# The experts' stage of a decoder kernel: tokens sorted by expert and gathered in tiles, in place of every expert for every token

### What is the reference?

```python
def _L0_ffn_ref(x, Wr, br, W1, b1, W2, b2):
    import jax, jax.numpy as jnp
    import numpy as np
    B, T, D, E, K = (2, 512, 256, 8, 2)
    H = 2 * D
    logits = jnp.einsum('btd,de->bte', x, Wr) + br
    topv, topi = jax.lax.top_k(logits, K)
    sel_mask = jax.nn.one_hot(topi, E, dtype=logits.dtype).sum(-2) > 0
    neg_inf = jnp.finfo(logits.dtype).min
    gates = jax.nn.softmax(jnp.where(sel_mask, logits, neg_inf), axis=-1)
    h = jax.nn.relu(jnp.einsum('btd,edh->bteh', x, W1) + b1)
    out = jnp.einsum('bte,bteh,ehd->btd', gates, h, W2)
    out = out + jnp.einsum('bte,ed->btd', gates, b2)
    return out
...
x = _layernorm(x + _L0_attn_ref(x, ...), axis=-1)
x = _layernorm(x + _L0_xattn_ref(x, ctx_1024, ...), axis=-1)
x = _layernorm(x + _L0_ffn_ref(x, L0_ffn_Wr, L0_ffn_br, L0_ffn_W1, L0_ffn_b1, L0_ffn_W2, L0_ffn_b2), axis=-1)
x = _layernorm(x + _L1_attn_ref(x, ...), axis=-1)
x = _layernorm(x + _L1_xattn_ref(x, ctx_1024, ...), axis=-1)
x = _layernorm(x + _L1_ffn_ref(x, ...), axis=-1)
```

### What does the change do?

The stage runs straight through, without a loop over bodies. It first routes all 2048 tokens at once: two choices per token give 4096 places, which are sorted by expert and padded to whole tiles, at most J = 39 tiles of 128 places with one expert each. The token numbers of every tile and the place of every choice are computed with counts by matmul and comparisons on VectorE, and go to integer tables. The tokens' rows are stored to HBM; then for each tile GpSimd gathers 128 rows by index, TensorE turns them, VectorE copies the expert's W1 (its index read into a register) to one of two buffers, and "h", ReLU and "o" run for that expert alone; VectorE adds b2 and SP stores the tile's rows to HBM. When all tiles are stored, GpSimd gathers for each of 16 tiles of tokens the two result rows of every token (32 gathers), VectorE adds them scaled by the gates to x, and each group of four tiles is normalised. b2 is loaded broadcast over the partitions.

```diff
-def stage_moe(nc, shared, w):
+def stage_moe(nc, shared, w, rows, expert_rows):
...
+    J = T * TOP_K + E - 1
+    JW = J + 1
+    RING, YRING = 8, 4
+    WHOLE = 12582912.0
+    I32 = mybir.dt.int32
...
+        ps = Psum(shared, 0, None, True)
+        for b in range(NB):
+            for c in range(KC):
+                ps.fill(("xt", b, c), 2 * (b % 2) + c)
+        ps.fill("route", 6)
+        ps.fill("before", 7)
+        ps.fill("source", 6)
+        for j in range(J):
+            ps.fill(("tr", j), j % 2)
+            ps.fill(("h", j), 2 + j % 2)
+            ps.fill(("o", j), 4 + j % 2)
+        ps.finish(shared, 1)
...
+        @block.sync
+        def _(sp):
+            sp.dma_start(rows.rearrange("(t p) d -> p t d", p=P), x_all[:]).then_inc(rows_saved, 16)
+            for j in range(J):
+                sp.wait_ge(y_ready, j + 1)
+                sp.dma_start(expert_rows[j * P:(j + 1) * P, :], y[:, j % YRING, :]).then_inc(y_saved[j % YRING], 16)
...
+            def turn(j):
+                key = ("tr", j)
+                pe.wait_ge(landed[j % RING], (j // RING + 1) * 16)
+                wait_empty(pe, key)
+                for c in range(KC):
+                    mm = nc.tensor.transpose(ps.ap(key)[:, c * P:(c + 1) * P], got[:, j % RING, c * P:(c + 1) * P], ident[:])
+                mm.then_inc(ps.sem_filled(key), 1)
 
+            for b in range(NB):
+                for c in range(KC):
+                    key = ("xt", b, c)
+                    wait_empty(pe, key)
+                    for t in range(TB):
+                        mm = nc.tensor.transpose(ps.ap(key)[:, t * P:(t + 1) * P],
+                                                 x_all[:, b * TB + t, c * P:(c + 1) * P], ident[:])
+                    mm.then_inc(ps.sem_filled(key), 1)
+                if b:
+                    route(b - 1)
+            route(NB - 1)
+            pe.wait_ge(sel_ready, 1)
+            wait_empty(pe, "before")
+            out = ps.ap("before")[:, 0:(T + 1) * E].rearrange("p (t e) -> p t e", e=E)
+            nc.tensor.matmul(out, earlier[:], sel[:], start=True, stop=False, skip_group_check=True)
+            for t in range(T):
+                mm = nc.tensor.matmul(out[:, t + 1:, :], ones[:], sel[:, t:t + 1, :].broadcast_to([P, T - t, E]),
+                                      start=False, stop=t == T - 1, skip_group_check=True)
+            mm.then_inc(ps.sem_filled("before"), 1)
+            wait_empty(pe, "source")
+            for i in range(TOP_K * T):
+                if i % 8 == 0:
+                    pe.wait_ge(row_ready, i // 8 + 1)
+                mm = nc.tensor.matmul(ps.ap("source")[:, 0:JW], is_row[:, i // 8 % 2, i % 8, :], is_tile[:, i, :],
+                                      start=i == 0, stop=i == TOP_K * T - 1)
+                if i % 8 == 7:
+                    mm.then_inc(ps.sem_filled("source") if i == TOP_K * T - 1 else slots_ready, 1)
+            pe.wait_ge(experts_ready, 1)
+            turn(0)
+            for j in range(J + 1):
+                if j + 1 < J:
+                    turn(j + 1)
+                if j < J:
+                    key = ("h", j)
+                    pe.wait_ge(W1_ready, j + 1)
+                    wait_drained(pe, ("tr", j))
+                    wait_empty(pe, key)
+                    for ch in range(HC):
                         for c in range(KC):
+                            mm = nc.tensor.matmul(ps.ap(key)[:, ch * P:(ch + 1) * P],
+                                                  W1[:, j % 2, c, ch * P:(ch + 1) * P],
+                                                  gotT[:, j % 2, c * P:(c + 1) * P], start=c == 0, stop=c == KC - 1)
+                    mm.then_inc(ps.sem_filled(key), 1)
+                if j:
+                    key = ("o", j - 1)
+                    e = nc.tensor.value_load(expert_int[0:1, j - 1:j], min_val=0, max_val=E - 1)
+                    wait_drained(pe, ("h", j - 1))
+                    wait_empty(pe, key)
+                    for c in range(HC):
+                        mm = nc.tensor.matmul(
+                            ps.ap(key)[:, 0:D], hT[:, (j - 1) % 2, c * P:(c + 1) * P],
+                            w["W2"][:, bass.ds(e, 1), c, :].rearrange("p e m -> p (e m)"),
+                            start=c == 0, stop=c == HC - 1)
+                    mm.then_inc(ps.sem_filled(key), 1)
 
         @block.scalar
         def _(act):
+            for b in range(NB):
+                for c in range(KC):
+                    key = ("xt", b, c)
+                    wait_filled(act, key)
+                    nc.scalar.copy(xT[:, b % 2, c, :], ps.ap(key)).then_inc(ps.sem_drained(key), 1)
+            act.wait_ge(experts_ready, 1)
+            for j in range(J + 1):
+                if j < J:
+                    key = ("tr", j)
+                    if j >= 2:
+                        wait_filled(act, ("h", j - 2))
+                    wait_filled(act, key)
+                    nc.scalar.copy(gotT[:, j % 2, :], ps.ap(key)[:, 0:KC * P]).then_inc(ps.sem_drained(key), 1)
+                if j == 1:
+                    act.wait_ge(score_ready, 1)
+                    nc.scalar.activation(gates[:, 1, :], score[:, 1, :], ACT.Exp).then_inc(exp_ready, 1)
+                if j:
+                    key = ("h", j - 1)
+                    e = nc.scalar.value_load(expert_int[0:1, j - 1:j], min_val=0, max_val=E - 1)
+                    if j >= 3:
+                        wait_filled(act, ("o", j - 3))
+                    wait_filled(act, key)
+                    for c in range(HC):
+                        ins = nc.scalar.activation(hT[:, (j - 1) % 2, c * P:(c + 1) * P],
+                                                   ps.ap(key)[:, c * P:(c + 1) * P], ACT.Relu,
+                                                   bias=w["b1"][:, bass.ds(e, 1), c])
+                    ins.then_inc(ps.sem_drained(key), 1)

         @block.vector
         def _(dve):
...
+            def copy_W1(j):
+                e = nc.vector.value_load(expert_int[0:1, j:j + 1], min_val=0, max_val=E - 1)
+                nc.vector.tensor_copy(W1[:, j % 2], w["W1"][:, bass.ds(e, 1)].rearrange("p e c m -> p (e c) m")
+                                      ).then_inc(W1_ready, 1)
...
+            nc.vector.tensor_tensor(above[:], other, mine, ALU.is_gt)
+            chained(nc.vector.tensor_tensor(equal[:], other, mine, ALU.is_equal))
+            before = w["before"][:].unsqueeze(1).broadcast_to([P, T, E, E])
+            chained(nc.vector.tensor_tensor(equal[:], equal[:], before, ALU.mult))
+            chained(nc.vector.tensor_tensor(above[:], above[:], equal[:], ALU.add))
+            chained(nc.vector.tensor_reduce(rank[:], above[:], AX.X, ALU.add))
+            nc.vector.tensor_scalar(sel[:, 0:T, :], rank[:], TOP_K - 0.5, None, ALU.is_lt).then_inc(sel_ready, 1)
+            dve.wait_ge(sel_ready, 1)
...
+            chained(nc.vector.tensor_scalar(tiles_up[:], ps.ap("before")[:, T * E:(T + 1) * E], 1.0 / P,
+                                            (P / 2 - 0.5) / P, ALU.mult, ALU.add))
+            chained(nc.vector.tensor_scalar(tiles_up[:], tiles_up[:], WHOLE, None, ALU.add))
+            chained(nc.vector.tensor_scalar(tiles[:], tiles_up[:], -WHOLE, None, ALU.add))
+            chained(nc.vector.tensor_tensor(ahead[:], w["before"][:], tiles[:].unsqueeze(1).broadcast_to([P, E, E]),
+                                            ALU.mult))
+            chained(nc.vector.tensor_reduce(first[:], ahead[:], AX.X, ALU.add))
...
+            for i in range(TOP_K * T // 8):
+                if i >= 2:
+                    dve.wait_ge(slots_ready, i - 1)
+                nc.vector.tensor_tensor(is_row[:, i % 2], row_of[:, 8 * i:8 * i + 8].unsqueeze(2).broadcast_to(
+                    [P, 8, P]), cols[:].unsqueeze(1).broadcast_to([P, 8, P]), ALU.is_equal).then_inc(row_ready, 1)
+            wait_filled(dve, "source")
+            nc.vector.tensor_copy(source_int[:], ps.ap("source")[:, 0:JW]).then_inc(ps.sem_drained("source"), 1)
+            chained(nc.vector.tensor_copy(slot_int[:], slot_of[:]))
+            dve.wait_ge(exp_ready, 1)
+            chained(nc.vector.tensor_scalar(total[:], gates[:, 1, :], 1.0, None, ALU.add))
+            chained(nc.vector.reciprocal(gates[:, 0, :], total[:]))
+            chained(nc.vector.tensor_tensor(gates[:, 1, :], gates[:, 1, :], gates[:, 0, :], ALU.mult))
+            for j in range(2):
+                copy_W1(j)
+            for j in range(J):
+                if j + 2 < J:
+                    wait_filled(dve, ("h", j))
+                    copy_W1(j + 2)
+                key = ("o", j)
+                e = nc.vector.value_load(expert_int[0:1, j:j + 1], min_val=0, max_val=E - 1)
+                if j >= YRING:
+                    dve.wait_ge(y_saved[j % YRING], 16 * (j // YRING))
+                wait_filled(dve, key)
+                nc.vector.tensor_tensor(y[:, j % YRING, :], ps.ap(key)[:, 0:D],
```

(248 more changed lines are left out.)

87 lines of the change are left out of this document (4 added, 83 removed).

### Where does the old version spend its time?

The page is one execution under the profiler, slowest core; times in us unless marked ns, Lnnn a source line. Parts: engine busy times, 40 slices in busy tenths (PEclk is TensorE's granted clock), DMA queues, the critical chain, the costliest instruction groups (busy, mean ns, idle before and its releaser), DMA issues. The chain is left out here.

```text
span 4528.4 us, 86857 instructions
## 1 busy us (share of the span) xinstructions
PE 4319.2 (95%) x31280; PEld 2741.0 (61%) x31280; DVE 2929.5 (65%) x10319; ACT 2628.3 (58%) x6816; POOL 1169.0 (26%) x733
## 2 busy tenths in 40 slices
PE   8989998899998799999999999999999999999994
PEld 5556665566666466666666666666666666666663
DVE  3532222777778687777777777777777777777762
ACT  2222222666667476666666666666666666666661
POOL 1100000000000343333333333333333333333320
PEclk9999999999999899999999999999999999999997
DMA  4000001000000100111001110111011100111001
GB/s 166 21 1 0 0 0 54 1 2 18 15 18 2 55 20 20 49 27 31 25 16 48 35 28 20 49 29 34 20 49 28 31 25 19 44 42 27 15 15 40
DMA packets 82598, 128.90 MB, mean 28 GB/s; under 512 B 16028, under 2 KB 50832, under 8 KB 81808
## 3 DMA queue, kind: packets, MB, share of 16 engines
q1 hardware_dynamic: 82192, 123.55, 9.6%
HBM read 69.01 MB, written 4.19 MB: 16 GB/s over the span
## 5 line engine op out<-in xcount | busy, mean ns | idle before, releaser
L465 PE MATMUL psum<-f_wqkv,f_xsT 128*128 128x512 f32 x2304 | 1076.9, 595 | 3.6 <-ACT f_raw L612 2.0
L834 POOL TENSOR_TENSOR f_raw<-f_rot 128x512 f32<-128x512 f32 x384 | 488.7, 1273 | 1746.2 <-DVE f_rot L692 1746.2
L626 ACT ACTIVATE f_prob<-f_prob,f_nb,f_rq 128x128 f32<-128x128 f32 x1536 | 740.4, 488 | 20.2 <-DVE f_nb L740 19.3
L732 DVE CUSTOM_DVE_ANT_0 f_prob<-psum,f_band 128x128 f32<-128x128 f32 x1536 | 353.8, 286 | 418.0 <-PE psum L496 416.7
L465 PEld LDWEIGHTS psum<-f_wqkv,f_xsT 128*128 128x128 f32 x2304 | 401.1, 191 | 322.2 <-issue 318.3
L839 POOL TENSOR_TENSOR f_rn<-f_ss,f_half_pow 128x32 f32<-128x32 f32 x96 | 522.2, 5439 | 11.1
L562 PE MATMUL psum<-f_xnT,f_w 128*128 128x512 f32 x960 | 437.6, 595 | 1.8 <-ACT f_xnT L647 1.1
L592 ACT COPY f_pT<-psum 128x512 f32<-128x512 f32 x192 | 111.7, 582 | 478.9 <-PE psum L445 478.8
L610 ACT ACTIVATE f_sq<-psum 128x512 f32<-128x512 f32 x384 | 229.5, 598 | 259.0 <-PE psum L465 258.9
L755 DVE TENSOR_SCALAR f_prob<-f_prob,f_rs 128x128 f32<-128x128 f32 x1536 | 350.1, 291 | 13.8 <-DVE f_rs L749 0.3
L546 PE MATMUL psum<-f_wo,f_oT 128*128 128x256 f32 x1536 | 351.0, 381 | 5.8 <-ACT f_oT L640 2.2
(11 more groups left out here) (211 smaller groups left out, 7932.3 us busy)
## 6 DMA issues: line engine op xcount, KB each, us to landing
f_v_near<-f_v SPq DMA_DIRECT2D x168, 256.0 KB, 3.6
f_wqkv<-in_Wqkv SPq DMA_DIRECT2D x36, 512.0 KB, 5.7
w_moe_W<-in_L_ffn_W SPq DMA_DIRECT2D x2, 4096.0 KB
f_w<-in_W SPq DMA_DIRECT2D x12, 640.0 KB
f_wo<-in_Wo SPq DMA_DIRECT2D x6, 1024.0 KB, 6.4
f_xs<-x_all SPq DMA_DIRECT2D x24, 254.0 KB
h_mask_int<-in_mask_BxSxS_ik SPq DMA_DIRECT2D x16, 256.0 KB, 2.5
f_w<-in_W SPq DMA_DIRECT2D x6, 682.0 KB
```

The costliest lines, as they stand in the source:

```text
L465: mm = nc.tensor.matmul(ps.ap(step), xsT[:, c, t * P:(t + 1) * P], wqkv[:, c, i * HALF:(i + 1) * HALF], start=c == 0, stop=c == KC - 1)
L626: ex = nc.scalar.activation(pr, pr, ACT.Exp, bias=nb[:, t % 2, h:h + 1], scale=rq8[:, t, h:h + 1], accum_out=sums[:, t % 2, h:h + 1])
L732: red = nc.vector.tensor_tensor_reduce(prob[:, (4 * n + 2 * j + i) % 16, :], ps.ap(key)[:, j * P:(j + 1) * P], band[:, min(t, 1), :], 1.0, ...
L834: nc.gpsimd.tensor_tensor(raw[:, (4 * t + i) % 8, :], rot[:, n % 2, 0, :], rot[:, n % 2, 1, :], ALU.add).then_inc(rope_done, 1)
```

### What were the times without the change?

| what | value |
|---|---|
| time, median of 3 (lowest to highest) | 4533.4 us (4530.3 to 4535.44) |
| profiled execution: its own time, its span | 4530.23 us, 4528.4 us |
| TensorE busy, of the span | 4319.2 us (95%) |
| VectorE busy | 2929.5 us (65%) |
| ScalarE busy | 2628.3 us (58%) |
| GpSimd busy | 1169.0 us (26%) |
| mean granted TensorE clock | 0.986 |

### What was predicted before the run?

The prediction took TensorE to set the experts' stage's length until another engine takes over: 60 + 195 + 70 = 325 us in place of 482, a gain of 157 us, so 4376 us; 80% range 4290 to 4470 us.

### What happened to the run time?

The kernel now needs 4.5% less time.

The changed kernel takes 4331.1 us (median of 4, 4325.2 to 4334.2) against 4531.9 us before: ratio 0.9554, 95% interval 0.9541 to 0.9567, a gain of about 201 us. The forecast was 4376 us, a gain of 157 us.

What follows compares the result with a forecast made beforehand.

Steps and rivals of the forecast that it cites:

- TensorE's price of a tile: Experts' loop: "o" four products of 0.23 us, "h" and two transposes 1.6 us; 2.5 us per tile, 99 us for 39.
- Five us for a tile: Experts' loop: 5 us allowed per tile, 195 us, for register loads, W1 copy, b2 and gathers beyond TensorE's 2.5 us.
- The 1.2 us put for it: Experts' loop: VectorE's copy of 1024 elements of W1, about 1.2 us by 426 ns for 256 elements.
- The head: Serial part before the loop: transposes, four routes, some thirty VectorE operations, counting matmuls and first gather; 60 us.
- the tail: Behind the loop, TensorE without work: last store lands, 32 gathers, a last LayerNorm; 70 us.
- The forecast's routes: Serial part before the loop: four routes of up to 3.6 us each.
- the 2 us allowed: Behind the loop: 32 gathers of result rows at an allowed 2 us each.
- The rival: Register loads and gathers make a tile 10 us, a final gather 3 us; about 4603 us; chance of slower 0.06.

### Why was the prediction right in direction and 45 us short in size?

**Main cause: TensorE works on 39 pairs of a tile and an expert in place of 128, and it paces both kernels.** A pair is two groups of products, "h" and "o". Before, a pair took 3.44 us, start to start, with TensorE busy for 470.5 of the stage's 482.7 us. Leaving out 96 of the 128 pairs of the old kernel took 329 us off its time, 3.43 us each. In the sorted loop a tile takes 3.73 us, again with TensorE busy throughout (147.60 of 148.21 us); taking half of "o" away shortened it by 0.86 us, just that half, and the time by 34 us. So the pairs went from 440 to 148 us.

**What was given back.** Of these 292 us about 90 came back: what is not pairs took 42 us of the old stage, and now routing ahead of the loop takes 66.9 us and collecting the results behind it 64.8 us. That leaves 202 us, and the medians differ by 201.

**TensorE's price of a tile: the step that was wrong.** The prediction put "o" at four products of 0.23 us and TensorE's share of a tile at 2.5 us. Each f32 product leaves two records in the trace (312 records for 39 tiles of four), so a group's busy time divided by its records is half a product: "o" takes 1.73 us, not 0.93. The eight products of "h" and the two transposes were priced alike, at 0.16 us each, 1.6 us in all; a product of "h" takes 0.22 us and a transpose, which leaves one record, 0.11 us, 2.0 us in all. A tile takes 0.22 + 1.78 + 1.73 = 3.73 us of TensorE. Counting pairs, not records, would have come near: 484 us of busy time over 128 pairs are 3.78 us.

**Five us for a tile: the term that made the forecast short.** The prediction didn't trust TensorE to be the limit and allowed 195 us for the loop, because of register loads, gathers and the copy of W1. It took 148.2 us. With the expert fixed beforehand and no register load left in the loop, a tile still took 3.73 us; in the changed kernel itself VectorE waits 1.75 us for "o" in each tile, and GpSimd 2.79 us for a free place in its ring. The copy of W1 takes 0.69 us. The 1.2 us put for it do not follow from the row they were taken from: 426 ns for 256 elements of an operation with two inputs are 1.7 us by proportion, and such an operation on 1024 elements took 1.22 us. The allowance of 5 us for a tile alone made the forecast 47 us too slow. The head's and the tail's errors, 6.9 us too fast and 5.2 us too slow, nearly cancel by luck, which leaves 45 us. At its own 2.5 us for a tile the forecast would have had 99 us for the loop, 49 us too little.

**The head: right, a little low.** 60 us were forecast, 66.9 us were measured. TensorE's granted clock was 0.50 throughout, the lower of its two levels, 1.2 GHz, after 5.5 us of idling. The forecast's routes, at up to 3.6 us each, came from a row at this clock already (0.50 there too) and took 3.42 us; the matmuls that count (7.5 us) and list the tokens (13.9 us) had no price of their own in its estimate. In the three variants of the changed kernel that were run, whose edits touch the loop and the tail and in one case also the register loads of the first two tiles, TensorE's clock was higher in the head's first 10 us (0.75 to 0.84 between 263 and 268 us, in place of 0.50), and the head took 62.7 to 63.8 us. So some 3 us of the 6.9 go with the clock; the other part is not placed.

**The tail: right, for another mix.** 70 us were forecast, 64.8 us measured. A gather takes 1.25 us from start to start, not the 2 us allowed. 32 of them are 40 us, but without any gather the tail still took 37.6 us, as the sums and the four LayerNorms then stand alone; the gathers add 27.2 us. That the sum came near is luck: the gathers were put too dear, and the work between and behind them too cheap. Some 15 of the 27 us are waits of VectorE for GpSimd: the power that a LayerNorm needs stands there behind the eight gathers of the next group, and VectorE waits 5.8 to 6.8 us for it three times, and 1.1 to 1.3 us where there are no gathers. Another order was not tried. The next stage begins 4.8 us after VectorE's last operation, where it was 0.4 us in the kernel before and 2.2 us without the gathers; why wasn't tried.

**The rival** that a tile costs 10 us and the change makes the kernel slower had no ground: with half of "o" left out the loop ran at 2.87 us for a tile, so no engine but TensorE needs more than that.

### What carries over to other kernels?

Price a matmul stage by the period from one group of products to the next in the timeline, and check what one record stands for, before dividing busy time by a count. When work on a saturated engine falls to a third, expect the period of what remains to stay near its old price unless another engine's sum for one turn is really larger; here the register loads, and the gathers with a ring ahead of them, hid behind TensorE. Charge the sorting itself where nothing overlaps it: here the routing ahead and the collecting behind, 132 us, are nearly as much as the 148 us of experts' work, and they are what another change should overlap.

### What did the runs show of the hardware?

- In the first 20.0 us of the changed kernel's head TensorE was recorded busy throughout and was granted 0.50, the lower of its two levels (1.2 GHz). In the run with the expert fixed beforehand the same 96 records were granted 0.59 on average and took 17.2 us. TensorE had been idle for 5.5 us in both; what set them apart was not tried.
- A gather of 128 rows of 1 KB keeps GpSimd for 0.95 us (1.18 us for the first one of the loop), and 1.25 us pass from start to start. The first rows are there for VectorE 2.84 us after the gather begins (476.44 to 479.28).
- Where a gather and a copy of W1 run at once, they can both lengthen, as at the start of the loop in the changed kernel's timeline:

```profile
323.98 0.95 POOL L1674 DMA_INDIRECT m_got<-token_rows,m_source_int  x1 [0.30 <-issue]
324.85 0.69 DVE L1542 COPY m_W<-w_moe_W 128x1024 f32 x1 [1.04 <-issue]
325.24 1.13 POOL L1674 DMA_INDIRECT m_got<-token_rows,m_source_int  x1 [0.30 <-issue]
...
325.97 0.90 DVE L1542 COPY m_W<-w_moe_W 128x1024 f32 x1 [0.43 <-issue]
```

The gather takes 1.13 us in place of 0.95, the copy 0.90 in place of 0.69. The Trainium skill (SBUF — State Buffer, "Who interferes with whom") has the two engines share a pair of ports under an exclusive lock. The trace agrees in so far as both are held up here, by about 0.2 us, but neither for the whole length of the other; that the ports are the cause was not tried. With the expert fixed beforehand the two meet in every tile of the steady loop, and there nearly nothing is lost: the gather at 409.06 us takes 1.00 us, and the copy that begins within it, at 409.25, still 0.69. In the steady loop of the changed kernel they do not meet (404.96 + 0.95 ends before 405.99).
